# Half-array products and a compact state in decayed linear attention; product-key sums on GpSimd; one ScalarE table set for exp and log

### What does this kernel compute?

```python
# attention of block 1 (16 heads of 64), q rotated, k and v ternary
weights = einsum("bihd,bjhd->bhij", q, k) * decay * beta_k      # decay[h,i,j] = alpha[h]**(i-j), causal
out = einsum("bhij,bjhd->bihd", weights, v).reshape(b, t, INNER) @ Wo.T
# product keys of block 1 (8 heads, 32 x 32 keys, top 8)
sim = einsum("pbnhd,hkpd->pbnhk", q, keys)
sx, ix = top_k(sim[0], 8);  sy, iy = top_k(sim[1], 8)
scores, pk = top_k((sx[..., :, None] + sy[..., None, :]).reshape(b, n, 8, 64), 8)
out = sum over the 8 heads and 8 best of softmax(scores) * gelu(x . wd[index]) * wu[index]
```

### Which lines change?

- In attention, a score product of a pair of heads was one matmul of all 128 rows against queries laid out by head with zeros; now it is two matmuls of 64 rows each, one for each head, into two banks. The state was a 128 x 128 block for each pair of heads with unused corners; now it is 128 x 64, read by matmuls of 64 rows and 64 columns and updated by two VectorE operations for a unit where there were eight. The state's increment is made for each head alone.
- The reads of the state all go ahead of the products within the tile, and the transposes of the next queries behind them. Keys are transposed in bf16 from where they lie, and ScalarE's copy to fp32 ahead of it is left out.
- The loop over the six middle steps is written out.
- In product keys GpSimd makes the sums of all 8 heads; VectorE had made those of the last head.
- ScalarE loads one table set that holds exp and log at the start of the product-key stage.

```diff
+EXP_LN_SET = 6
...
-        qbd = [mm.sb(f"q_by_head{c}", [P, HB, 2, P]) for c in range(2)]
+        qf = [mm.sb(f"q_feat{c}", [P, HB, P]) for c in range(2)]
...
-        k32 = mm.sb("k_fp32", [P, W])
...
-        wT = [mm.sb(f"wT{c}", [P, UH, P]) for c in range(2)]
+        wT = [mm.sb(f"wT{c}", [P, 2, HB, P]) for c in range(2)]
...
-        st = [mm.sb(f"att_state{b}", [P, IB, P]) for b in range(B)]
+        st = [mm.sb(f"att_state{b}", [P, IB, HD]) for b in range(B)]
+        ident16 = mm.sb("ident_bf16", [P, P], BF16)
+        kT16 = s.bank[2][:].bitcast(BF16)[:, 0:W]
...
-            with eng.Fori(0, TB - 2) as k:
+            for k in range(TB - 2):
...
-                        later(a, scored, n * 2 - 2)
-                        a.activation(k32[:], s.kt[:, bass.ds(i + b * TB, 1), W * c:W * (c + 1)].rearrange("p a c -> p (a c)"),
-                                     ACT.Copy).then_inc(k32_done, 1)
...
-                        a.activation(kf[c][:].rearrange("p j t -> p (j t)"), s.bank[2][:], ACT.Copy).then_inc(kf_done, 1)
+                        a.activation(kf[c][:].rearrange("p j t -> p (j t)"), kT16, ACT.Copy).then_inc(kf_done, 1)
                         a.wait_ge(q_turned, n + 1)
-                        for k in range(2):
-                            rows = slice(HD * k, HD * (k + 1))
-                            a.activation(qbd[c][rows, :, k, :], s.bank[1][rows, :].rearrange("p (j t) -> p j t", t=P),
-                                         ACT.Copy).then_inc(qbd_done, 1)
+                        a.activation(qf[c][:].rearrange("p j t -> p (j t)"), s.bank[1][:], ACT.Copy).then_inc(qf_done, 1)
...
+                v.tensor_copy(ident16[:], s.ident[:]).then_inc(init, 1)
...
-                            v.tensor_tensor(wT[c][:, 4 * k:4 * (k + 1), :], s.bank[3 + k][:].rearrange("p (h t) -> p h t", t=P),
-                                            s.dd[:, UH * c + 4 * k:UH * c + 4 * (k + 1), :], ALU.mult).then_inc(w_done, 1)
+                            heads = s.dd[:, UH * c:UH * (c + 1), :].rearrange("p (j k) t -> p j k t", k=2)
+                            v.tensor_tensor(wT[c][:, k], s.bank[3 + k][:].rearrange("p (j t) -> p j t", t=P), heads[:, :, k, :],
+                                            ALU.mult).then_inc(w_done, 1)
...
-                        later(v, s_done, n * UH)
-                        for j in range(HB):
-                            for k in range(2):
-                                rows, cols = slice(HD * k, HD * (k + 1)), slice(HD * k, HD * (k + 1))
-                                block_ = st[b][rows, HB * c + j, cols]
-                                v.scalar_tensor_tensor(block_, block_, s.dt[rows, HB * c + j, P - 1:P],
-                                                       s.bank[6][rows, P * j + HD * k:P * j + HD * (k + 1)], ALU.mult, ALU.add).then_inc(s_done, 1)
+                        later(v, s_done, n)
+                        state = st[b][:, HB * c:HB * (c + 1), :]
+                        v.tensor_tensor(state, state, bc(s.dt[:, HB * c:HB * (c + 1), P - 1], 2, HD), ALU.mult).then_inc(s_scaled, 1)
+                        v.wait_ge(s_scaled, n + 1)
+                        v.tensor_tensor(state, state, s.bank[6][:, 0:HB * HD].rearrange("p (j c) -> p j c", c=HD), ALU.add).then_inc(s_done, 1)
...
-                            last = pe.matmul(s.bank[3 + j // 2][:, 2 * P * (j % 2):2 * P * (j % 2 + 1)], kf[c][:, j, :],
-                                             qbd[c][:, j].rearrange("p k t -> p (k t)"), start=True, stop=True)
-                            if j % 2 == 1:
-                                last.then_inc(scored, 1)
+                            for k in range(2):
+                                rows = slice(HD * k, HD * (k + 1))
+                                last = pe.matmul(s.bank[3 + k][:, P * j:P * (j + 1)], kf[c][rows, j, :], qf[c][rows, j, :], start=True, stop=True)
+                                if j == HB - 1:
+                                    last.then_inc(scored, 1)
...
-                            last = pe.transpose(s.bank[2][:, P * j:P * (j + 1)], k32[:, P * j:P * (j + 1)], s.ident[:])
+                            k_pair = s.kt[:, bass.ds(i + b * TB, 1), W * c + P * j:W * c + P * (j + 1)].rearrange("p a c -> p (a c)")
+                            last = pe.transpose(kT16[:, P * j:P * (j + 1)], k_pair, ident16[:])
...
-                        later(pe, s_done, (n - UNITS + 1) * UH)
+                        later(pe, s_done, n - UNITS + 1)
+                        for j in range(HB):
+                            for k in range(2):
+                                rows = slice(HD * k, HD * (k + 1))
+                                pe.matmul(s.bank[5][rows, P * j:P * (j + 1)], st[b][rows, HB * c + j, :], qd[c][rows, j, :],
+                                          start=j == 0, stop=False, skip_group_check=True)
                         pe.wait_ge(vb_done, n + 1)
                         pe.wait_ge(w_done, n * 2 + 2)
                         for j in range(HB):
-                            if j == HB - 1 and nxt is not None:
-
-                                turn_queries(nxt)
-                            pe.matmul(s.bank[5][:, P * j:P * (j + 1)], st[b][:, HB * c + j, :], qd[c][:, j, :], start=True, stop=False)
                             for k in range(2):
                                 last = pe.matmul(s.bank[5][HD * k:HD * (k + 1), P * j:P * (j + 1)], vb[c][:, 2 * j + k, :],
-                                                 wT[c][:, 2 * j + k, :], start=False, stop=True)
+                                                 wT[c][:, k, j, :], start=False, stop=True, skip_group_check=True)
                         last.then_inc(o_ready, 1)
+                        if nxt is not None:
+                            turn_queries(nxt)
                         pe.wait_ge(kend_done, n + 1)
-                        later(pe, s_done, n * UH)
+                        later(pe, s_done, n)
                         for j in range(HB):
-                            pair = slice(2 * j, 2 * j + 2)
-                            last = pe.matmul(s.bank[6][:, P * j:P * (j + 1)], kend[c][:, pair, :].rearrange("p h c -> p (h c)"),
-                                             vb[c][:, pair, :].rearrange("p h c -> p (h c)"), start=True, stop=True)
+                            for k in range(2):
+                                last = pe.matmul(s.bank[6][HD * k:HD * (k + 1), HD * j:HD * (j + 1)], kend[c][:, 2 * j + k, :],
+                                                 vb[c][:, 2 * j + k, :], start=True, stop=True)
...
-                        if n is not None and h < GH:
+                        if n is not None:
...
+                a.add_instruction(mybir.InstLoadActFuncSet(name=nc.get_next_instruction_name(), act_func_set_id=EXP_LN_SET, engine=mybir.EngineType.Activation))
...
-                            if h < GH:
-                                a.wait_ge(sums_done, n * GH + (h + 1))
-                            else:
-                                a.wait_ge(last_sums_done, n + 1)
+                            a.wait_ge(sums_done, n * PH + (h + 1))
...
-                        if h == 4 and n is not None:
-
-                            v.wait_ge(sel_done, n * PH + 4)
-                            outer_sum(v, u, GH).then_inc(last_sums_done, 1)
```

More of the change, by code:

```diff
@@ L1288, in phase_attend @@
         q_turned = mm.sem("q_turned")
-        k32_done = mm.sem("k32_done")
         qd_done = mm.sem("qd_done")
-        qbd_done = mm.sem("q_by_head_done")
+        qf_done = mm.sem("q_feat_done")
         kf_done = mm.sem("kf_done")
@@ L1300, in phase_attend @@
         s_ready = mm.sem("att_s_ready")
+        s_scaled = mm.sem("att_s_scaled")
         s_done = mm.sem("att_s_done")
@@ L1347, in _ @@
             def _(a):
-                a.wait_ge(init, 2 * B)
                 def step(prev, unit, nxt):
@@ L1400, in _ @@
                     v.memset(st[b][:], 0.0).then_inc(init, 1)
-                for c in range(2):
-                    v.memset(qbd[c][:], 0.0).then_inc(init, 1)
-                v.wait_ge(init, 2 * B)
+                v.tensor_copy(ident16[:], s.ident[:]).then_inc(init, 1)
+                v.wait_ge(init, B + 1)
                 def step(prev, unit, nxt):
@@ L1407, in step @@
                         n, c = number(unit), unit[2]
-                        v.wait_ge(qbd_done, n * 2 + 2)
+                        v.wait_ge(qf_done, n + 1)
                         v.tensor_tensor(qd[c][:], s.bank[1][:].rearrange("p (j t) -> p j t", t=P), s.dt[:, HB * c:HB * (c + 1), :],
@@ L1446, in _ @@
                 pe.wait_ge(c_in, 32)
-                pe.wait_ge(init, 2 * B)
+                pe.wait_ge(init, B + 1)
                 def turn_queries(nxt):
@@ L1459, in step @@
                         pe.wait_ge(kf_done, n + 1)
-                        pe.wait_ge(qbd_done, n * 2 + 2)
+                        pe.wait_ge(qf_done, n + 1)
                         later(pe, w_done, n * 2)
```

(13 more changed lines are left out.)

### What did one profiled run look like?

The page is one execution under the profiler, slowest core; times in us unless marked ns, Lnnn a source line. Parts: engine busy times, 40 slices in busy tenths (PEclk is TensorE's granted clock), DMA queues, the critical chain, the costliest instruction groups (busy, mean ns, idle before and its releaser), DMA issues. The chain is left out here.

```text
span 1523.5 us, 20501 instructions
## 1 busy us (share of the span) xinstructions
PE 1167.9 (77%) x6962; PEld 878.3 (58%) x6962; DVE 993.9 (65%) x1896; ACT 692.1 (45%) x1357; POOL 500.3 (33%) x331
## 2 busy tenths in 40 slices
PE   2559889998898378908776999999987576666664
PEld 1338877788776355804232777777753454555554
DVE  6855676566753721335468788888731888888895
ACT  5563332333324224425986333333315556666554
POOL 0024543345431200003430111111001777777774
PEclk9879999999999658958998999999988878888887
DMA  1000000000000001000000000000020000000000
GB/s 44 16 0 1 0 0 0 0 0 0 0 1 10 1 4 56 1 25 22 1 0 28 1 0 0 0 0 0 1 91 0 1 1 0 0 0 0 0 0 28
DMA packets 16872, 12.72 MB, mean 8 GB/s; under 512 B 3896, under 2 KB 14653, under 8 KB 16701
## 3 DMA queue, kind: packets, MB, share of 16 engines
q1 hardware_dynamic: 16828, 12.18, 2.7%
HBM read 11.12 MB, written 1.05 MB: 8 GB/s over the span
## 5 line engine op out<-in xcount | busy, mean ns | idle before, releaser
L1760 PE MATMUL bank<-ident,selected 128*128 128x128 f32 x1024 | 168.9, 325 | 109.3 <-DVE selected L1821 102.6
L1715 POOL TENSOR_TENSOR sums<-sim 128x1024 f32<-128x1024 f32 x112 | 226.1, 2044 | 46.2 <-DVE selected L1821 46.2
L1760 PEld LDWEIGHTS bank<-ident,selected 128*128 128x128 f32 x1024 | 144.2, 170 | 145.9 <-DVE selected L1821 123.2
L1821 DVE SCALAR_TENSOR_TENSOR selected<-sums,best,bank 128x1024 f32<-128x1024 f32 x128 | 160.3, 1275 | 37.5 <-ACT bank L1787 37.1
L477 POOL TENSOR_TENSOR off<-at,levels 128x512 f32<-128x512 f32 x80 | 117.3, 1484 | 201.8 <-DVE at L511 163.2
L1787 ACT ACTIVATE bank<-sums,shift 128x1024 f32<-128x1024 f32 x128 | 141.6, 1114 | 61.8 <-DVE selected L1821 58.3
L1392 POOL TENSOR_TENSOR vb<-v_tern,beta_k 128x512 f32 (+1 forms) x32 | 33.4, 1044 | 271.8 <-PE bank L1517 231.9
L1166 POOL TENSOR_TENSOR raw<-rope_part 128x512 f32<-128x512 f32 x32 | 42.6, 1332 | 236.8 <-DVE rope_part L1062 236.6
L642 PE MATMUL bank<-tt,off 128*128 128x128 f32 x640 | 95.2, 300 | 3.6 <-DVE tt L533 3.6
L579 ACT ACTIVATE rr<-bank 128x512 f32<-128x512 f32 x80 | 47.8, 597 | 95.3 <-PE bank L642 95.3
L642 PEld LDWEIGHTS bank<-tt,off 128*128 128x128 f32 x640 | 87.3, 213 | 5.0 <-issue 4.9
(11 more groups left out here) (366 smaller groups left out, 2687.9 us busy)
## 6 DMA issues: line engine op xcount, KB each, us to landing
w<-L_ffn_W SPq DMA_DIRECT2D x8, 256.0 KB
x<-L_attn_x SPq DMA_DIRECT2D x2, 512.0 KB, 4.5
wq_bn<-L_ffn_w_q SPq DMA_DIRECT2D x1, 1024.0 KB, 4.9
out<-pk_out SPq DMA_DIRECT2D x4, 256.0 KB, 2.3
wk<-L_attn_WkT SPq DMA_DIRECT2D x1, 512.0 KB, 3.5
wv<-L_attn_WvT SPq DMA_DIRECT2D x1, 512.0 KB, 4.8
wq<-L_attn_WqT SPq DMA_DIRECT2D x1, 512.0 KB, 3.3
wo<-L_attn_WoT SPq DMA_DIRECT2D x1, 512.0 KB, 4.6
```

What stands on the lines that cost most here:

```text
L1715: return eng.tensor_tensor(sums[h % RING][:], bc(sim[u][:, h, :], 2, NK), bc(sim[u][:, PH + h, :], 1, NK), ALU.add)
L1760: last = pe.matmul(ct[j // 4][:, P * (j % 4):P * (j % 4 + 1)], sel[h % RING][:, P * j:P * (j + 1)], s.ident[:], start=h == 0 and j % 4 == ...
L1821: v.scalar_tensor_tensor(sel[r][:], sums[r][:].rearrange("p i j -> p (i j)"), best[u][:, h, PK - 1:PK], soft[h % SOFT], ALU.is_ge, ALU.mul ...
```

### What were the times without the change?

| what | value |
|---|---|
| time, median of 3 runs | 1524.21 us (1524.06 to 1525.92) |
| the profiled execution's own time | 1525.35 us |
| span in the profile | 1523.5 us |
| TensorE matmul busy | 1167.9 us (77%) |
| VectorE busy | 993.9 us (65%) |
| ScalarE busy | 692.1 us (45%) |
| GpSimd busy | 500.3 us (33%) |

### Did it help?

Run time went down by 5.8%.

The changed kernel took 1437.76 us (median of 4 runs, 1429.61 to 1439.66) beside 1524.38 us for the kernel before: ratio 0.9419, 95% interval 0.9387 to 0.945. That is 86.6 us less where about 116 us were forecast. The profiled execution is the fastest of the four (1429.61 us, span 1427.8 us).

The account below looks back on a forecast made before the run. The prediction took TensorE to bound attention and VectorE to pace the product keys. Savings of 64 and 57 us, together 121 us off 1524 us, gave 1403 us, shaded to 1408 us, range 1375 to 1455.

Parts of the forecast that it names:

- 64 us for attention: Attention stage: a unit falls from 8.50 to 6.5 us, 2.0 us less over 32 units, or 64 us.
- 57 us for the product keys: Product-key stage: a tile falls from 20.40 to 16.6 us, 3.8 us less over 15 tile periods, or 57 us.
- Attention is bound by TensorE: Attention stage: TensorE sets its time, busy for 59.86 of 60 us at full granted clock, 8.50 us a unit.
- Two halves of the array run together: Attention products on TensorE: saves 0.9 us on scores, 0.9 on state read, 0.6 on state product and key transposes.
- TensorE would wait on the loop through query sums, turn and copy, 0.4 us a unit: Attention unit: TensorE no longer covers the loop query sums, turn, copy, scores, which adds 0.4 us, giving 6.5 us.
- VectorE's state update shrinks off the path: Attention unit: VectorE's state update falls from 2.46 to 0.8 us, by estimate, off the path.
- VectorE waited 2.08 us a tile behind ScalarE's two table loads, and that goes: Product-key tile: VectorE's 2.08 us wait behind the two table loads goes.
- Without its outer sum VectorE needs 2.4 us less a tile, and the tile shrinks by it: Product-key tile: VectorE's 2.41 us outer sum goes; with the table-load wait also gone, 15.9 us of 20.40 us is left.
- GpSimd is the closest bound behind VectorE: Product-key tile: GpSimd's eight sums at 1.89 us and the smaller combination take 16.1 us, now the closest bound.

### Why was the prediction right in its direction and too large in its sum?

The change saved 86.6 us (1524.38 to 1437.76 us). About 53.5 us of it came from attention (with the attention part alone the kernel took 1471.25 us beside 1524.77 us), 33.0 us from the single table set (1438.25 us with that added and head 7's sums still on VectorE), and 0.5 us, less than the runs can tell from nothing, from the move of those sums to GpSimd. The forecast had 64 us for attention and 57 us for the product keys, 121 us, shaded to 116 us.

- **Attention is bound by TensorE: right.** TensorE was busy for 59.86 of 60 us before and for 49.17 of 50 us after, at the full granted clock both times.
- **Two halves of the array run together: right, with the terms of the sum mis-sized.** That neighbouring pieces lie on different halves is the main cause of the attention saving: with the same pieces ordered one half after the other the unit, 6.76 us in the changed kernel, took 8.37 us, nearly the 8.50 us of before. Pairs in turn made a group of 16 records in 1.02 to 1.09 us, which apart took 1.50 to 1.64 us: 1.5 times as fast. The Trainium skill, in "TensorEngine Tiling (Array Packing)", section "Theoretical Speedup", gives up to 2 times for a dimension of at most 64; here the measurement stays well below. The forecast took 0.9 us off the scores, 0.9 us off the state read and 0.6 us off the state's increment and the key transposes; 0.65, 0.45 and 0.41 us came off. The product within the tile, for which the forecast had nothing, fell by 0.59 us (1.62 to 1.03 us), and the other groups took 0.36 us more.
- **TensorE would wait on the loop through query sums, turn and copy, 0.4 us a unit: wrong.** It stands idle for 0.8 us in 50 us, about 0.1 us a unit. That the forecast of 6.5 us came so near to 6.76 us is partly luck: without this term it would have been 6.1 us.
- **VectorE's state update shrinks off the path: right.** It went from 2.46 to 0.84 us a unit, and with the halves apart, the new update included, the unit was 8.37 us beside 8.50 us before.
- **VectorE waited 2.08 us a tile behind ScalarE's two table loads, and that goes: right.** Taking the loads out alone was worth 33.0 us; in the traces it shortened the tile by 1.77 us in the mean (20.41 to 18.63 us), and the rest lies outside the 15 tile periods.
- **Without its outer sum VectorE needs 2.4 us less a tile, and the tile shrinks by it: the step that failed.** ScalarE's program has the copy of the previous tile between the exponentials of heads 4 and 5, and it waits there for TensorE's up product (3.04 us of idle time in most tiles). With the sum on VectorE the two engines came to head 5 at nearly the same time: VectorE waited 0.27 us for ScalarE in every second tile and not at all in the others. When the sum left, VectorE waited 1.75 us and more at the same place. With head 7's sums put back on VectorE the kernel took 1438.25 us beside 1437.76 us. With the copy moved behind head 7 it took 1397.31 us and the tile 16.01 us; with the copy there and the sum back on VectorE it took 1436.0 us. So the move is worth 39 us once the copy is out of the way, and next to nothing before. The forecast read the share of VectorE in the tile and did not ask which engine would be next to arrive at head 5.
- **GpSimd is the closest bound behind VectorE: right, but not reached.** It made eight sums and the combination in 16.0 us (16.1 us forecast), and set the tile only after the copy had moved.
- **A cost not counted:** the 128 x 8 subtraction that gives the softmax shift took 1.27 us in most tiles instead of 0.35 us. It ended with the GpSimd sum beside it in both kernels, and after the change that sum had longer to run (below). The 128 x 64 subtraction ahead of it went the other way, from 0.78 to 0.23 us, so some 0.4 us more are left on VectorE's part of the tile.

The kernel after is also less steady (1429.61 to 1439.66 us) than with the copy moved behind head 7 (1396.11 to 1397.88 us). In its trace the five of 14 tiles (the last two left out) in which ScalarE idles for 4.4 to 4.7 us are the five in which TensorE's granted clock was 0.72 over the 6 us ahead of the copy; in the nine others it was 1.00. In the kernel with the halves apart, whose product-key code is the same, it was 0.72 in 13 of 14 tiles, and the stage took 290.3 us from the first to the last selection beside 284.9 us. With the copy moved each tile but the first took 16.0 us, although the granted clock there was only 0.91 to 0.96 in stretches of 40 to 50 us. So the number of tiles at the lower clock is the likely source of the spread; no run held the clock fixed to show it.

### What carries over to other kernels?

Before work is taken off an engine, look at what the next instruction on that engine waits for besides the work: here another engine's in-order program arrived at nearly the same time, so most of 2.4 us of removed work became waiting (1.75 us and more). An instruction that waits for a slow producer should not stand between two short steps of a loop that others wait for; a copy that nobody needs soon goes to the end. Half-array matmuls paid here only where neighbours in program order used different halves and, for the one group that shows it, where no whole-array matmuls stood between them.

### What did the runs show of the hardware?

- 16 fp32 records on 64-row or 64-column parts of the array took 1.02 to 1.09 us with the halves in turn and 1.50 to 1.64 us with one half after the other, both with 128 columns streamed. Eight records on the whole array with 128 columns (the output projection) took 0.89 us in the kernel before and 1.04 us after, so two halves in turn took about as long as one whole. With 64 columns (the state increment) the gain was small: 0.81 against 0.90 us. The state read, whose two halves write different partitions of one PSUM bank, gained as much as the scores, which write two banks.
- Halves in turn in runs of four records, between whole-array records, took 0.37 us a run, 0.09 us a record (the product within the tile of the kernel before); 16 in a row took 0.06 us a record.
- A small VectorE operation with both inputs in SBUF lasted until GpSimd's operation beside it ended. The shift (128 x 8) had a median of 348 ns before and 1268 ns after; the subtraction `rel` (128 x 64) had 783 ns before and 225 ns after. In the kernel after, the shift of 1301.80 us ended at 1303.07 us, and GpSimd's sums were

```profile
1297.37 11.28 POOL L1709 TENSOR_TENSOR sums<-sim 128x1024 f32<-128x1024 f32 x6
```

  that is 1.88 us each, the third of which ends at 1303.01 us. The same holds for all 64 shifts of four traces (the kernel before, the one after, the one with the copy moved behind head 7, and the one with head 7's sums back on VectorE): each began during a GpSimd sum, took 0.34 to 1.83 us, and ended 0.04 to 0.07 us after that sum, if the time of a group of sums is divided evenly. `rel` ended 0.07 to 0.16 us after one. The Trainium skill, in "SBUF — State Buffer", section "Who interferes with whom", says that a VectorE instruction with two SBUF inputs contends with a GpSimd instruction that reads SBUF, and calls the pair of ports that the two engines share "an exclusive lock". The traces agree for these two; the selection, which has one of its inputs in PSUM, kept its 1.27 us throughout. No run here took GpSimd away, so what the shift takes alone is not known.
